# Another order of a step's work, the product of the context on GpSimd, and the next maximum's rows sent first

**Profile.** One profiled execution on the slowest core, in us unless ns is written; L12 is line 12 of the kernel. 1 busy time (PEld: TensorE's weight loads), 2 busy tenths in 40 slices (PEclk: granted clock), 3 DMA queues, 4 the chain that ended last, 5 costly groups with the idle time before them and its releaser, 6 DMA issues.

```text
span 931.3 us, 17206 instructions
## 1 busy us (share of the span) xinstructions
PE 855.4 (92%) x6146; PEld 429.6 (46%) x6146; DVE 718.3 (77%) x1335; ACT 543.1 (58%) x1152; POOL 251.0 (27%) x460
## 2 busy tenths in 40 slices
PE   2986867999999999999999999999999999999978
PEld 2753655754434444344444444444444344443447
DVE  1288203688899888998889988999888898888436
ACT  3253411156767666776677666766666666666641
POOL 7323210013223332333222332223331122211210
PEclk8998977999999999999999999999999999999989
DMA  8385799144466545765457644676446664450012
GB/s 274 103 261 145 199 223 234 64 58 70 76 109 97 70 82 81 109 93 75 76 87 109 91 69 81 89 109 74 84 77 89 104 76 68 78 91 14 8 26 82
DMA packets 54332, 93.22 MB, mean 100 GB/s; under 512 B 13268, under 2 KB 39144, under 8 KB 51944
## 3 DMA queue, kind: packets, MB, share of 16 engines
q1 hardware_dynamic: 47592, 73.26, 47.1%
q0 software_dynamic: 4032, 14.68, 5.8%
q10 hardware_dynamic: 2624, 4.19, 1.3%
HBM read 70.53 MB, written 18.87 MB: 96 GB/s over the span
## 4 chain that ended last, share of the span: by engine, by line
PE 68%; DVE 14%; ACT 8%; issue 4%; DMA 3%; SPq 2%; POOL 1%; ACTq 0%; POOLq 0%; DVEq 0%
PE ps L1043 20%; PE ps L1012 17%; PE ps L1028 16%; DVE mx L803 8%; PE ps L950 6%; ACT work L671 5%; PE ps L1015 4%; PE ps L1079 3%; DMA work<-in_L_ffn_w 2%; DVE cT L818 2%; PE ps L935 1%; DVE qst L751 1%; ACT qst L622 1%; DVE hn L728 1%; PE ps L992 1%
## 5 line engine op out<-in xcount | busy, mean ns | idle before, releaser
L803 DVE TENSOR_REDUCE mx<-ps 128x1 f32<-128x512 f32 (+3 forms) x912 | 540.9, 649 | 96.6 <-PE ps L1015 55.3
L671 ACT ACTIVATE work<-ps 128x512 f32<-128x512 f32 (+1 forms) x960 | 462.3, 563 | 199.1 <-PE ps L1028 197.9
L1012 PE MATMUL ps<-kst,qst 96*128 96x512 bf16 (+3 forms) x1152 | 315.5, 329 | 7.9 <-DVE mx L803 6.6
L1028 PE MATMUL ps<-qst,kst 99*128 99x512 bf16 (+3 forms) x1152 | 302.5, 327 | 8.0 <-ACT work L671 5.1
L568 POOL TENSOR_SCALAR_AFFINE_SELECT work<-work 128x512 f32<-128x512 f32 x192 | 127.6, 670 | 387.5 <-ACT work L671 387.3
L1043 PE MATMUL ps<-work,vst 128*32 128x512 f32 (+3 forms) x2304 | 215.8, 492 | 0.7 <-POOL work L568 0.7
L1012 PEld LDWEIGHTS ps<-kst,qst 96*128 96x128 bf16 x1152 | 111.4, 97 | 132.9 <-DVE mx L803 86.4
L1028 PEld LDWEIGHTS ps<-qst,kst 99*128 99x128 bf16 x1152 | 100.1, 97 | 149.4 <-issue 54.4
L1015 PE MATMUL ps<-mask_r,mask_l 128*128 128x128 bf16 x768 | 147.9, 219 | 0.0
L1043 PEld LDWEIGHTS ps<-work,vst 128*32 128x32 f32 x2304 | 60.2, 109 | 92.7 <-issue 48.8
L1015 PEld LDWEIGHTS ps<-mask_r,mask_l 128*128 128x128 bf16 x768 | 75.3, 98 | 15.1
(11 more groups left out here) (88 smaller groups left out, 467.9 us busy)
## 6 DMA issues: line engine op xcount, KB each, us to landing
qst<-q_parts SPq DMA_DIRECT2D x144, 128.0 KB, 6.8
kst<-k_parts SPq DMA_DIRECT2D x144, 128.0 KB, 7.4
work<-in_L_ffn_w POOLq DMA_DIRECT2D x12, 1024.0 KB, 12.8
vst<-v_ones SPq DMA_DIRECT2D x24, 512.0 KB, 10.9
q_parts<-qT SPq DMA_DIRECT2D x64, 96.0 KB, 2.0
work<-in_L_ffn_w ACTq DMA_DIRECT2D x4, 1024.0 KB, 9.6
v_ones<-vt SPq DMA_DIRECT2D x16, 256.0 KB, 3.6
q_parts<-qst SPq DMA_DIRECT2D x16, 192.0 KB, 2.8
```

Of the source, the lines that this page charges most:

```text
L671: act.activation(dst, src, ACT.Exp).then_inc(key_used, 1)
L803: dve.tensor_reduce(mx[:, heads[0]:heads[-1] + 1, i, half], src, AX.X, ALU.max).then_inc(nat_used, 1)
L1012: last = pe.matmul(o, qst[0:KS, s.u, q0:q0 + P], kst[0:KS, s.u, S * a + k0:S * a + k0 + w], start=True, stop=not diag)
L1028: last = pe.matmul(ps[:, ST_BANK + unit % ST_RING, x_h * w:(x_h + 1) * w], kst[0:KM, s.u, S * a + P * j:S * a + P * (j + 1)], qst[0:KM, s. ...
```

**Old kernel.**

| | before |
|---|---|
| time, median of 3 runs (lowest to highest) | 931.34 us (930.67 to 931.71) |
| time of the profiled execution | 933.07 us |
| span of its profile | 931.3 us |
| busy: TensorE, VectorE, ScalarE, GpSimd | 92%, 77%, 58%, 27% |
| chain that ended last: TensorE, VectorE, ScalarE, issue | 68%, 14%, 8%, 4% |

**Task.**

```python
h = jnp.take(W, x, axis=0)                               # (2, 1024, 256)

def attn(x, Wqkv_w, Wqkv_b, out_w, out_b):
    q, k, v = split(x @ Wqkv_w.T + Wqkv_b)               # 16 heads of 16
    mask = jnp.triu(jnp.full((S, S), -10000.0), 1)
    for _ in range(3):
        scores = jnp.einsum('bthd,bshd->bhts', q, k / 4) + mask
        q = jnp.einsum('bhts,bshd->bthd', softmax(scores), v)
    return q.reshape(B, S, D_MODEL) @ out_w.T + out_b

def ffn(x, w1, w2):
    mid = jnp.einsum('amh,ehn->aemn', x, w1)
    return jnp.einsum('aemn,enh->amh', mid, w2)

h = h + attn(layernorm(h), ...)
h = h + ffn(layernorm(h), w1, w2)
```

**Modification.** The string ORDER is replaced. The counts of its words are the same; the places differ: the two divisions of the last context move relative to their turns and the units around them, max1 now comes behind eight chunks B and behind the last two products V of the group before, and the other ten products come as one, three, one, one, one, one and two in a row, where they came in five pairs. The multiplication by the reciprocal, two to a step, moves from VectorE to GpSimd, with the waits that it had; VectorE keeps the reciprocal. In the SyncE queue the three rows of the next group's first maximum are sent ahead of the parts of the last context, and no longer behind them.

```diff
 ORDER = """
-    A A B B A A B B B A A B max1 V V A
-    B B A copy1 B ctx0 A B A ctx1 B A A B V V
-    hi A B B B A A rest B V V copy0 A A B B
-    A mid A B A B A B A low parts0 B A B qt0 B
-    B A A V V B A A A B qt1 B A B A B
-    A B A max0 B A B V V B B A A A B B
-    B A A B V V B parts1
+    ctx0 B A A B B A A B A B A V V max1 B
+    A copy1 B A A B B A A B B V B B A A
+    ctx1 B A A B B A B V V V hi B copy0 A B
+    A B A V parts0 B B A B A A B A B A B
+    A V rest mid A low A A B B B V B B qt0 A
+    A B A A B V max0 A B A B A A A B
+    B A B qt1 V V parts1 B
 """
@@ SyncE, step
                     load(s.add(2))
+                if has_next:
+                    max_to_stack(s.add(1), 0)
                 if has_ctx:
                     c = s.add(-1)
...
                     sp.sem_inc(scratch[c.u], 16 * (CWRITES - QWRITES))
-                if has_next:
-                    max_to_stack(s.add(1), 0)
@@ GpSimd
+            def scale_context(s, T, split):
+
+                pool.wait_ge(den_ready, 2 * s.n + T + 1)
+                if T == 0 and split and s.n > 0:
+                    pool.wait_ge(q_rows, 2 * s.n + 2)
+                    pool.wait_ge(split_pool, 2 * s.n)
+                if T == 0 and not split:
+                    pool.wait_ge(q_rows, 2 * (STEPS - BG) + 2)
+                    if s.n > STEPS - BG:
+                        pool.wait_ge(ctx_turned, s.n - (STEPS - BG))
+                pool.tensor_tensor(cn[:, :, T, :], cT[:, T, :, 0:HD], rden[:, T].unsqueeze(2).broadcast_to([P, 16, HD]),
+                                   ALU.mult).then_inc(ctx_ready, 1)
+
             def step(s, has_ctx, has_split, has_next):
                 c = s.add(-1)
                 for what, *at in PLAN:
+                    if what == "ctx" and has_ctx:
+                        scale_context(c, at[0], has_split)
...
             over_steps(step)
+            scale_context(Step(0, STEPS - 1), 0, False)
+            scale_context(Step(0, STEPS - 1), 1, False)
@@ VectorE
-            def divide(s, T, split):
+            def divide(s, T):
 
                 dve.wait_ge(pv_copied, 2 * s.n + T + 1)
                 dve.reciprocal(rden[:, T], cT[:, T, :, HD]).then_inc(den_ready, 1)
-                dve.wait_ge(den_ready, 2 * s.n + T + 1)
-                if T == 0 and split:
-                    dve.wait_ge(q_rows, 2 * s.n + 2)
-                elif T == 0:
-                    dve.wait_ge(q_rows, 2 * (STEPS - BG) + 2)
-                    if not (isinstance(s.n, int) and s.n == STEPS - BG):
-                        dve.wait_ge(ctx_turned, s.n - (STEPS - BG))
-                dve.tensor_tensor(cn[:, :, T, :], cT[:, T, :, 0:HD], rden[:, T].unsqueeze(2).broadcast_to([P, 16, HD]),
-                                  ALU.mult).then_inc(ctx_ready, 1)
```

More of the change, by code:

```diff
@@ L99 @@
 ORDER = """
-    A A B B A A B B B A A B max1 V V A
-    B B A copy1 B ctx0 A B A ctx1 B A A B V V
-    hi A B B B A A rest B V V copy0 A A B B
-    A mid A B A B A B A low parts0 B A B qt0 B
-    B A A V V B A A A B qt1 B A B A B
-    A B A max0 B A B V V B B A A A B B
-    B A A B V V B parts1
+    ctx0 B A A B B A A B A B A V V max1 B
[3 more added lines that the diff above has]
+    A V rest mid A low A A B B B V B B qt0 A
+    A A B A B V max0 A B A B B A A A B
+    B A B qt1 V V parts1 B
 """
@@ L888, in step @@
                     if what == "ctx" and has_ctx:
-                        divide(s.add(-1), at[0], has_split)
+                        divide(s.add(-1), at[0])
                     if what == "qt" and has_split:
@@ L903, in _ @@
             last_step = Step(0, STEPS - 1)
-            divide(last_step, 0, False)
+            divide(last_step, 0)
             tail_norm(0)
             turn_context(last_step, 1)
-            divide(last_step, 1, False)
+            divide(last_step, 1)
             turn_last(last_step)
```

**Forecast.** VectorE, busy 54.52 of 60 us, was taken to limit the attention steps. From 931.3 us, 19.6 for products moved off it and 2 for the order were taken, 1 added for the tail: 911 us, range 895 to 930.

**After the run.** The edit saved 3.7% of the run time.

The changed kernel takes 896.48 us (median of 4 runs, 895.78 to 898.36) beside 931.53 us for the kernel before: a ratio of 0.9625, with a 95% interval of 0.9605 to 0.9645. The profiled execution took 898.36 us and its span is 896.5 us. The later experiments ran on two chips, on which the kernel before took 936.65 us and 937.38 us. On the second of them the changed kernel was measured again: 897.13 us, a ratio of 0.9554 (0.9513 to 0.9596), where 0.9625 was expected.

The account below looks back on a forecast made before the run.

Parts of the forecast that it names:

- The forecast of faster: Whole kernel: 911 us, range 895 to 930; chances faster 0.72, same 0.08, slower 0.20.
- The step that failed: Attention steps: VectorE limits, its idle time stays; two products of 0.425 us leave it in 23 steps, giving 19.6 us.
- The term for the order: Attention steps: mostly single products with the values, fewer VectorE idle times of 0.89 and 0.84 us; 2 us in all.
- The queue: SyncE queue: sending the maximum's rows first only keeps them from standing behind the parts, which now come later; no size given.
- The way to the other side: Second half's first chunk needs max1's rows, 3.6 us away; if exponentials stretch that, 1.2 us a step lost, 939 us; slower 0.20.
- The tail: End of the kernel: two further hand-overs and the slower product on GpSimd cost about 1 us.
- the 0.58 us that the prediction estimated: GpSimd in each step: one product of half the elements of a 1.157 us subtraction takes about 0.58 us.

**Why the prediction was right, and where its sum was wrong.**

**The cause of the gain.** It is the new order of a step's work: the string from which every engine takes its order, with the place of the maximum's rows in the SyncE queue that goes with it. With the new string and the new order of the queue, but the products left on VectorE, the kernel took 0.9540 of the time before (0.9517 to 0.9563), the whole gain, and 27.64 us a step as in the changed kernel. The old order made TensorE wait in each step for the other engines: 1.13 us ahead of the row scores (units A), whose banks VectorE frees, 0.63 us ahead of the scores by keys (chunks B), whose banks ScalarE frees, and 0.18 us ahead of the turns of the maxima. In the new order these are 0.16, 0.14 and 0.00 us, for the same matmuls (a wait being the time between the starts of two matmuls, less the shortest that the same pair takes in any trace). Now TensorE has no idle time in the steps (60.00 of 60 us) at a granted clock of 1.00. Steps with a split (in which a context is split into parts for the next round) and without one, which differ by 1.1 us of VectorE's work, both take 27.64 us; before they took 29.32 and 29.15 us. So TensorE's own work has become the limit.

**The forecast of faster, and the range.** 911 us was forecast, with a range of 895 to 930, and 896.48 us came out: the right way, near the lower end, with a gain of 35 us for a forecast of 20. That it fell inside the range is in part luck, as the term that made up nearly all of the forecast is not the one that gave the gain.

**The step that failed: VectorE limits and its idle time stays, so its products are the gain.** 19.6 us were put down to two products of 0.425 us in 23 steps, and 2 us to the order. The order alone gave everything. The products alone, in the old order, gave 14.4 us (0.9847, 0.9824 to 0.9870), and on top of the new order nothing that can be measured. One part of the reading was right: row scores did wait for VectorE, and without the products on it their wait fell from 1.13 to 0.18 us a step. But in the steps with a split the idle time did not stay. VectorE then stood idle for 3.09 us instead of 2.75, TensorE waited for ScalarE's banks instead (1.12 us ahead of the scores by keys, where it was 0.63), and only 0.43 of the 0.85 us came off; in the steps without a split it was 0.82. Nor was VectorE's load the limit, although it was busy for 91% of the time: with the new order and the products still on VectorE, it was busy for 57.67 of 60 us and row scores waited 0.15 us a step. The waiting came from where its work stood. In the kernel before, both divisions (a reciprocal and a product each), two turns and a maximum's negation, 2.9 us of work beside the row maxima, lay within 7 us of a step, and the longest wait of a row score, 0.38 us (0.70 in a step without a split), came right behind them; in the new order the divisions stand 9 us apart. Whether this alone would do was not tried.

**A warning in the trace before, and how far it went.** Steps without a split had 1.1 us less work for VectorE and were only 0.17 us shorter, which speaks against VectorE's load as the limit. It did not show that work taken off VectorE is worth little everywhere: the products, behind which row scores waited, gave 0.82 us in those very steps.

**The term for the order was mis-sized.** A tenth of a microsecond a step was allowed for fewer pairs of products with the values; the order was worth 1.68 us a step. The mechanism that was named, that pairs leave VectorE idle, is a small part of it: with the pairs put back into the changed kernel a step took 28.08 us, 0.44 more, and what TensorE then waited for was mostly the banks of the scores by keys (0.86 us for 0.14), less those of the row scores (0.29 for 0.16). The rest could not be put down to one kind of word. The old mix of score units and products with the new places of turns, maxima and splits took 28.88 us a step with a split; the new mix with the old places took 29.32 us, as long as before. Only the two together leave TensorE without such waits. Which of the single places matter most was not tried.

**The queue.** The prediction said that sending the next maximum's rows first only keeps them from standing behind the parts of the last context. So it was, and it is not small: with that undone the kernel took 1031.87 us, as the next step's first scores by keys waited up to 5.5 us for those rows, 93.7 us in all.

**The way to the other side did not come.** The fear was that the second maximum's rows land too late for the scores that read them. The path from that maximum's turn to its rows takes about 3.5 us, as before, and 3.8 us of TensorE's work now lie ahead of their use, where it was 5.5. TensorE and its weight loads waited only 2.6 us for such rows in the whole run. The prediction had counted four chunks of the scores by keys ahead of the use, where there are seven; even so the margin is only some 0.3 us.

**The tail.** 1 us was added for two further hand-overs; from the start of the last product with the values to the end it is 36.44 us, where it was 36.19, so 0.25 us.

**What to carry to other kernels.**

Where several engines walk through one order with short rings of buffers between them, compare steps that differ in one engine's work before taking a busy share for a limit: if the steps with less work are not shorter, the sum of that work is not what sets the time, though work at a place where another engine waits for it can still count. To find that place, take the time between the starts of successive instructions and put its excess down to the later one, which is the one that waited. Then look at what the best order could give, which is the step with the one engine that cannot be relieved never waiting, here 27.64 us of TensorE. A transfer that a new order needs earlier has to be moved in its queue with it, or the order costs more than it gives (1031.87 us here, for 931.53 to 936.65 before any change).

**What the runs showed of the hardware that was not expected.**

The GpSimd product of 128x256 float32 takes 0.619 us by its span in the profile, above the 0.58 us that the prediction estimated from half of a larger subtraction, and 1.46 times the 0.425 us on VectorE. The Trainium skill, in "GPSIMD Engine Reference", section 4.1 "Engine selection", gives about two times for two-input operations; the measurement decides here. Row maxima on VectorE kept their mean of 649 ns with the products on GpSimd beside them.

With the queue's order undone, TensorE stood still for some 5 us in a step, and after it the granted clock was 0.59 and 0.73 in two stretches of 5 us, a mix of the full level of 2.4 GHz and the half of 1.2 GHz; over 16 such steps the clock stood at the half level for 102 us, and the kernel took about 40 us beyond the waits themselves (1031.87 us, where these alone would have given about 990 us). In the changed kernel, whose TensorE does not stop in the steps, the clock is 1.00 there. The Trainium skill, in "TensorE: Matmul & The Clock Gate", section "HAM oscillation — how this bites in real kernels", describes the same: a wait for a DMA that comes back with each round of a loop lets the clock fall each time. This trace agrees for its 16 waits of 5.1 to 5.5 us.

A lone product with the values took TensorE 1.00 us from its start to the next unit's, while two in a row took 0.88 and 0.97 us. Single ones are therefore 0.15 us a pair dearer on TensorE, and cheaper for the step only because the waits ahead of the scores are shorter with them (0.30 us a step in the changed kernel, 1.15 us with its products in pairs).
